# Batches written out, split tail loads, keys in another bank, shared rotary low parts, and a turned identity

**Profile.** The page is one execution under the profiler, slowest core; times in us unless marked ns, Lnnn a source line. Parts: engine busy times, 40 slices in busy tenths (PEclk is TensorE's granted clock), DMA queues, the critical chain, the costliest instruction groups (busy, mean ns, idle before and its releaser), DMA issues.

```text
span 963.7 us, 17672 instructions
## 1 busy us (share of the span) xinstructions
PE 885.1 (92%) x5104; PEld 498.8 (52%) x5104; DVE 668.4 (69%) x1051; ACT 684.6 (71%) x1114; POOL 632.6 (66%) x445
## 2 busy tenths in 40 slices
PE   6979859999999999999988975999999999999985
PEld 3537524444444444458774842444444444446874
DVE  0677747788887878764465873878878887885445
ACT  2553559999999999980333465999999999995132
POOL 0138846787778777872343984787787788777134
PEclk9799979999999999999998997999999999999998
DMA  9663699988888888893501569999888888889201
GB/s 256 175 240 83 153 219 159 166 159 168 166 164 158 169 166 164 158 168 124 191 25 34 120 158 210 169 159 169 166 164 158 168 164 163 161 171 158 86 1 44
DMA packets 422976, 145.87 MB, mean 151 GB/s; under 512 B 407996, under 2 KB 416016, under 8 KB 421904
## 3 DMA queue, kind: packets, MB, share of 16 engines
q1 hardware_dynamic: 422192, 142.91, 72.4%
q0 software_dynamic: 576, 2.10, 0.6%
q10 hardware_dynamic: 160, 0.26, 0.1%
HBM read 23.85 MB, written 7.60 MB: 33 GB/s over the span
## 4 chain that ended last, share of the span: by engine, by line
PE 66%; issue 15%; POOL 8%; DMA 4%; SPq 2%; DVE 2%; ACT 1%; POOLq 0%; ACTq 0%; DVEq 0%
PE Oa L1133 18%; PE Sa L1104 17%; PE Sb L1104 17%; POOL g_lo L455 3%; PE Ta L1115 3%; PE Tb L1115 3%; DMA PT_dma<-P_parts 2%; PE Ob L1143 1%; SPq L346 1%; PE Sb L1240 1%; PE Sa L1157 1%; SPq L329 1%; PE Sb L1157 1%; POOL turned L398 1%; POOL Wq_lo L380 1%
## 5 line engine op out<-in xcount | busy, mean ns | idle before, releaser
L426 POOL TENSOR_TENSOR P_parts<-probs,P_parts 128x768 f16<-128x768 f32 x256 | 417.3, 1647 | 140.3 <-ACT P_parts L479 140.3
L479 ACT ACTIVATE P_parts<-probs 128x768 f16<-128x768 f32 x256 | 202.6, 844 | 21.9 <-DMA PT_dma<-P_parts 21.9
L816 DVE TENSOR_REDUCE nmax<-Sa 128x1 f32<-128x1024 f32 x128 | 156.7, 1224 | 55.7 <-PE Sa L1104 54.8
L582 ACT ACTIVATE probs<-Sa,nmax,scales 128x1024 f32<-128x1024 f32 x128 | 154.1, 1204 | 48.4 <-DVE nmax L819 42.0
L1104 PE MATMUL Sa<-K_hi,Q_parts 128*128 128x512 f16 x512 | 155.4, 385 | 23.9 <-ACT probs L582 23.9
L1104 PE MATMUL Sb<-K_hi,Q_parts 128*128 128x512 f16 x512 | 154.3, 383 | 13.4 <-ACT probs L582 8.4
L816 DVE TENSOR_REDUCE nmax<-Sb 128x1 f32<-128x1024 f32 x128 | 156.1, 1220 | 12.0 <-PE Sb L1104 7.4
L582 ACT ACTIVATE probs<-Sb,nmax,scales 128x1024 f32<-128x1024 f32 x128 | 154.3, 1205 | 1.1 <-DVE nmax L819 1.1
L1133 PE MATMUL Oa<-PT_dma,V_hi 128*64 128x512 f16 x768 | 132.3, 385 | 0.0
L1104 PEld LDWEIGHTS Sa<-K_hi,Q_parts 128*128 (+1 forms) x512 | 40.1, 98 | 105.2 <-issue 45.3
L1104 PEld LDWEIGHTS Sb<-K_hi,Q_parts 128*128 (+1 forms) x512 | 42.9, 98 | 93.8 <-issue 39.0
(11 more groups left out here) (303 smaller groups left out, 1537.9 us busy)
## 6 DMA issues: line engine op xcount, KB each, us to landing
Q_parts<-turned_parts SPq DMA_DIRECT2D x64, 128.0 KB, 2.4
TT<-ternary SPq DMA_DIRECT2D x2, 2304.0 KB, 8.6
Q_parts<-Q_parts SPq DMA_DIRECT2D x16, 256.0 KB, 3.0
PT_dma<-P_parts SPq DMA_TRANSPOSE x256, 3.9
ternary<-tern SPq DMA_DIRECT2D x1, 2304.0 KB, 7.7
wo<-in_L_attn_w_o_dram SPq DMA_DIRECT2D x4, 512.0 KB, 8.6
xq<-in_L_attn_x_dram SPq DMA_DIRECT2D x2, 1024.0 KB, 12.6
wq_low<-Wq_lo SPq DMA_DIRECT2D x1, 2048.0 KB, 14.2
```

The source lines that it names most:

```text
L426: nc.gpsimd.tensor_tensor(P_parts[:, n % DEEP, 1, :], probs[n % DEEP][:, KP * P:S], P_parts[:, n % DEEP, 0, :], ALU.subtract).then_inc(par ...
L479: return nc.scalar.activation(o, i, ACT.Copy, scale=scale)
L582: nc.scalar.activation(probs[n % DEEP], SS[n % 2][:, :], ACT.Exp, bias=nmax[:, n % 4:n % 4 + 1], scale=score_down, accum_out=den[:, n // 8 ...
L816: nc.vector.tensor_reduce(nmax[:, n % 4:n % 4 + 1], SS[n % 2][:, :], AX.X, ALU.max, negate=True).then_inc(row_max, 1)
```

**Starting point.**

| what | before |
|---|---|
| median of three runs | 964.31 us (957.38 to 964.38) |
| profiled execution, its time | 965.38 us |
| profiled execution, its span | 963.7 us |
| TensorE busy | 885.1 us, 92% of the span |
| ScalarE / VectorE / GpSimd busy | 684.6 / 668.4 / 632.6 us |
| DMA moved | 145.87 MB, of it 142.91 MB on the queue of SyncE |
| chain that ended last | TensorE 66%, issue 15%, GpSimd 8%, DMA 4% |

**Computes.**

```python
# x: (2, 1024, 256); 16 heads, rotary part 64, content part 128, value part 128
c_kv = x @ w_dkv                       # (.., 64)
c_q = x @ w_dq                         # (.., 192)
k_r = apply_rope(x @ w_kr, cos, sin)   # one rotary key for all heads
k_n = c_kv @ w_uk
q_r = apply_rope(c_q @ w_qr, cos, sin)
q_n = c_q @ w_uq
v = c_kv @ w_uv
scores = einsum('bqhd,bkhd->bhqk', concat(q_r, q_n), concat(k_r, k_n)) / sqrt(64 + 128)
out = einsum('bhqk,bkhd->bqhd', softmax(scores), v)
x = layernorm(x + out.reshape(b, s, 16 * 128) @ w_o)
# feed-forward with ternary weights, hidden size 682
s = mean(abs(w)); wq = clip(round(w / s), -1, 1) * s       # for w1, w3, w2
x = layernorm(x + (silu(x @ w1q.T) * (x @ w3q.T)) @ w2q.T)
```

**Modification.**

- `for b in range(B)` in place of a hardware loop over the two batches on TensorE, VectorE, ScalarE and GpSimd.
- SyncE: the first pair's probability transposes come right after the rotary moves; the waits for those moves to land stand at that pair's tile 8 (TensorE's stand two tiles before the pair's end). The two 1 MB loads are cut in four pieces each, issued behind pairs 0, 1, 3 and 5.
- Keys: the projection of keys and latents goes to banks `Oa`/`Ob` (one tensor `OO`), the sum vectors to `Sa`; the key products change sign through `k_minus`, so that GpSimd does one addition over 64 rows where it did two operations of 32; VectorE does `cq_lo` and `cq_s` before the two `kturn` products and `K_lo`; TensorE waits for the keys before query tile 3 and not before tile 0.
- Rotary low parts: VectorE does that of j = 1 for groups 0 to 2, GpSimd the rest.
- In the attention loop of VectorE, the reciprocal comes behind the two maxima, and the copy of the row (`row_out`) ahead of `transposed_low`.
- TensorE turns the identity 24 times before the first weights; the mean's product stands at head 9 in place of 8; ScalarE's absolute sums come behind `weights_out`.
- The tail's output projection is issued in another order (`early`: pairs 0 to 6, `late`: pair 7).

```diff
 KD = KT - KP
-LSTEPS = 11
+LSTEPS = 12
+WARM = 24
 FULL = 2.0 ** 15
 EXP0, PT0, PTL0, PV0, OUT0, ROW0, Y0, STORED0, READ0 = 2, DEEP, 2, 2, 1, 1, 2, 1, 1
...
@@ -324,28 +325,39 @@
                         sp.dma_start(Q_parts[64:128, t, :, :], Q_parts[0:64, t + 1, :, :]).then_inc(lat_moved, 16)
                     sp.wait_ge(lat_moved, (b * 2 * GROUPS + 2 * g + 2) * 16)
                     for j in range(2):
-                        sp.wait_ge(rope_lo, b * 2 * GROUPS + 2 * g + j + 1)
+                        sp.wait_ge(rope_lo[j], b * GROUPS + g + 1)
                         for s in range(4):
                             sp.dma_start(Q_parts[32 * j:32 * j + 32, 4 * g + s, :, :],
                                          turned_parts[32 * s:32 * s + 32, j, :, :]).then_inc(turned_out[j], 16)
-                for j in range(2):
-                    sp.wait_ge(turned_out[j], (b + 1) * 64 * GROUPS)
-
-                sp.wait_ge(q_ps, (b + 1) * 4 * GROUPS)
-                sp.wait_ge(wq_out, 16)
-                sp.wait_ge(wvo_out, 16)
-                sp.dma_start(Wvo_lo[:, :, :].rearrange("p j d -> p (j d)").bitcast(F), wvo_low).then_inc(wvo_in, 16)
-                sp.dma_start(xr[:, :, :], x_v[b]).then_inc(xr_in, 16)
-
-                with sp.Fori(0, PAIRS) as p:
+
+                def pair_sp(p, first):
                     pair = p + b * PAIRS
                     for n in range(TILES):
+                        if first and n == 8:
+                            sp.wait_ge(lat_moved, (b + 1) * 32 * GROUPS)
+                            for j in range(2):
+                                sp.wait_ge(turned_out[j], (b + 1) * 64 * GROUPS)
                         if n % 8 == 0:
                             hold(sp, pv_done, PV0 + pair * 2 + n // 8 - 1)
                         hold(sp, part_lo, DEEP + pair * TILES + n + 1)
                         sp.dma_start_transpose(PT_dma[:, 1 - n // 8, n // 4 % 2, :, n % 4 * P:n % 4 * P + P],
                                                P_parts[:, n % 4, :, :].rearrange("p c k -> p (c k)")
                                                ).then_inc(part_in[n % 4], 16)
+
+                def prefetch(c):
+                    part = slice(2 * c, 2 * c + 2)
+                    sp.dma_start(Wvo_lo[:, part, :].rearrange("p j d -> p (j d)").bitcast(F),
+                                 wvo_low[:, 2 * c * D:(2 * c + 2) * D]).then_inc(wvo_in, 16)
+                    sp.dma_start(xr[:, part, :], x_v[b][:, part, :]).then_inc(xr_in, 16)
+
+                pair_sp(0, True)
+                sp.wait_ge(q_ps, (b + 1) * 4 * GROUPS)
+                sp.wait_ge(wq_out, 16)
+                sp.wait_ge(wvo_out, 16)
+                for c, end in enumerate((2, 4, 6, PAIRS)):
+                    prefetch(c)
+                    with sp.Fori(max(1, end - 2), end) as p:
+                        pair_sp(p, False)

                 sp.wait_ge(ff_out, 16)
                 sp.wait_ge(pt_ps, (b + 1) * TILES * PAIRS + PT0)
...
@@ -380,29 +392,28 @@
                     nc.gpsimd.tensor_tensor(Wq_lo[:, j::4, c, :], src, Wq_hi[:, j::4, c, :].bitcast(F),
                                             ALU.subtract).then_inc(qr_lo, 1)

-            with pool.Fori(0, B) as b:
+            for b in range(B):
                 nc.gpsimd.memset(ones_b[:, :], 1.0).then_inc(ones_ready, 1)
                 pool.wait_ge(lim_step, b * LSTEPS + 5)
                 nc.gpsimd.tensor_tensor(pow_of, pow_in, minus_half[:, 0:2], ALU.pow).then_inc(lim_pow, 1)
                 pool.wait_ge(k_mul, b * 3 + 3)
-                nc.gpsimd.tensor_tensor(kmul[0:32, :], kmul[0:32, :], kturn[0:32, :], ALU.subtract).then_inc(k_rot, 1)
-                nc.gpsimd.tensor_tensor(kmul[32:64, :], kmul[32:64, :], kturn[32:64, :], ALU.add).then_inc(k_rot, 1)
+                nc.gpsimd.tensor_tensor(kmul[0:64, :], kmul[0:64, :], kturn[0:64, :], ALU.add).then_inc(k_rot, 1)
                 pool.wait_ge(k_rot_hi, b + 1)
-                pool.wait_ge(k_rot, b * 2 + 2)
+                pool.wait_ge(k_rot, b + 1)
                 nc.gpsimd.tensor_tensor(K_lo[0:64, :], kmul[0:64, :], K_hi[0:64, :], ALU.subtract).then_inc(k_rot_lo, 1)
                 for g in range(GROUPS):
                     for j, op in enumerate((ALU.subtract, ALU.add)):
                         pool.wait_ge(rope_mul, b * 4 * GROUPS + 4 * g + j + 3)
                         if g >= 1:
-                            pool.wait_ge(rope_lo, b * 2 * GROUPS + 2 * g + j - 1)
+                            pool.wait_ge(rope_lo[j], b * GROUPS + g)
                         nc.gpsimd.tensor_tensor(turned[:, j, :], qmul[:, 2 * j, :], qmul[:, 2 * j + 1, :],
                                                 op).then_inc(rope_sum, 1)
-                    for j in range(2):
+                    for j in range(2 if g == GROUPS - 1 else 1):
                         if g >= 1:
                             pool.wait_ge(turned_out[j], b * 64 * GROUPS + 64 * g)
                         pool.wait_ge(rope_hi, b * 2 * GROUPS + 2 * g + j + 1)
                         nc.gpsimd.tensor_tensor(turned_parts[:, j, 1, :], turned[:, j, :], turned_parts[:, j, 0, :],
-                                                ALU.subtract).then_inc(rope_lo, 1)
+                                                ALU.subtract).then_inc(rope_lo[j], 1)

                 def widen(group, h):

...
                     return nc.scalar.activation(o, i, ACT.Identity, scale=up)

-                act_.wait_ge(kv_ps, b + 1)
-                act_.wait_ge(lim_step, b * LSTEPS + 7)
-                scaled(K_hi[64:128, :], Sa[64:128, :], k_up[64:128]).then_inc(k_lat_hi, 1)
                 act_.wait_ge(cqa_ps, b + 1)
                 act_.wait_ge(lim_step, b * LSTEPS + 8)
                 scaled(cq_hi[:, :], Sb[:, :], cq_up).then_inc(cq_hid, 1)
                 act_.wait_ge(cqb_ps, b + 1)
                 for n in range(2):
                     scaled(cq_s[:, n * HALF:(n + 1) * HALF], TS[n][:, :], cq_up).then_inc(cq_hid, 1)
-                act_.wait_ge(k_rot, b * 2 + 2)
+                act_.wait_ge(kv_ps, b + 1)
+                scaled(K_hi[64:128, :], OO[64:128, :], k_up[64:128]).then_inc(k_lat_hi, 1)
+                act_.wait_ge(k_rot, b + 1)
                 copy(K_hi[0:64, :], kmul[0:64, :]).then_inc(k_rot_hi, 1)

...
-                dve.wait_ge(lim_step, L0 + 11)
+                dve.wait_ge(lim_step, L0 + 12)
                 dve.wait_ge(kv_ps, b + 1)
-                for out_rows, in_rows, o, table in ((slice(0, 64), slice(0, 64), kmul, tcos),
-                                                    (slice(32, 64), slice(0, 32), kturn, tsin),
-                                                    (slice(0, 32), slice(32, 64), kturn, tsin)):
-                    nc.vector.scalar_tensor_tensor(o[out_rows, :], Sa[in_rows, :], k_up[in_rows], table[in_rows, :],
+
+                def key_product(out_rows, in_rows, o, up, table):
+                    nc.vector.scalar_tensor_tensor(o[out_rows, :], OO[in_rows, :], up[in_rows], table[in_rows, :],
                                                    ALU.mult, ALU.mult).then_inc(k_mul, 1)
-                dve.wait_ge(k_lat_hi, b + 1)
-                nc.vector.scalar_tensor_tensor(K_lo[64:128, :], Sa[64:128, :], k_up[64:128], K_hi[64:128, :], ALU.mult,
-                                               ALU.subtract).then_inc(k_lat_lo, 1)
+
+                key_product(slice(0, 64), slice(0, 64), kmul, k_up, tcos)
                 dve.wait_ge(cq_hid, b * 3 + 1)
                 nc.vector.scalar_tensor_tensor(cq_lo[:, :], Sb[:, :], cq_up, cq_hi[:, :].bitcast(F), ALU.mult,
                                                ALU.subtract).then_inc(cq_lod, 1)
@@ -787,6 +796,18 @@
                     low = cq_s[64:128, n * HALF:(n + 1) * HALF]
                     nc.vector.scalar_tensor_tensor(low, TS[n][64:128, :], cq_up[64:128], low.bitcast(F), ALU.mult,
                                                    ALU.subtract).then_inc(cq_lod, 1)
+                key_product(slice(32, 64), slice(0, 32), kturn, k_up, tsin)
+                key_product(slice(0, 32), slice(32, 64), kturn, k_minus, tsin)
+                dve.wait_ge(k_lat_hi, b + 1)
+                nc.vector.scalar_tensor_tensor(K_lo[64:128, :], OO[64:128, :], k_up[64:128], K_hi[64:128, :], ALU.mult,
+                                               ALU.subtract).then_inc(k_lat_lo, 1)
+
+                def rotary_parts_low(g):
+                    dve.wait_ge(rope_hi, b * 2 * GROUPS + 2 * g + 2)
+                    if g >= 1:
+                        dve.wait_ge(turned_out[1], b * 64 * GROUPS + 64 * g)
+                    nc.vector.tensor_tensor(turned_parts[:, 1, 1, :], turned[:, 1, :], turned_parts[:, 1, 0, :],
+                                            ALU.subtract).then_inc(rope_lo[1], 1)

                 def latents_low(g, i):
                     for n in range(2):
@@ -807,6 +828,8 @@
                 for g in range(GROUPS):
                     rotate(g)
```

(84 more changed lines are left out.)

44 lines of the change are left out of this document (13 added, 31 removed).

**Predicted.** Attention was taken as bound by TensorE (busy 19.84 of 20 us), with gains only around it. The terms, 17 + 6 - 2 + 4 + 1 - 3 = 23 us, gave 941 us, 8 times in 10 between 927 and 953.

**After the run.** Run time went down by 2.7%.

The kernel after takes 935.63 us (median of four runs, 935.26 to 937.47) where the kernel before takes 962.34 us (four runs, 957.38 to 964.38). The ratio is 0.9728, with a 95% interval of 0.9702 to 0.9755: 2.7% faster, 26.7 us by the medians. The profiled execution took 935.58 us, its span is 933.7 us, 30.0 us less than that of before; the medians differ less because the profiled execution of before was one of its slower runs.

The account below looks back on a forecast made before the run.

Parts of the forecast that it names:

- The hole at the start of attention: Start of each batch's attention: TensorE's 9.82 us idle falls to 2 or 3, slow restart goes; 8.5 us per batch, 17 in all.
- The price of the moved loads: Attention's full stretch, 0.07 of DMA time free: the 2 MB of loads moved there cost about 3 us of waits in all.
- The keys: Before the first query product: TensorE's 3.34 us wait for the keys' low part goes; about 3 us per batch, 6 in all.
- VectorE's share of the rotary low parts: Query stage: VectorE's extra rotary subtractions eat perhaps 1 us per batch of the keys' gain, 2 us in the sum.
- Turning the identity: Weight stage: turning it while loads are awaited raises TensorE's clock sooner; loads and ScalarE copies then bound the stage; 4 us.
- Written-out batches and the tail's order: Batch loops written out and the tail's output projection in a new order: 1 us gained together.
- The way to end slower: Attention: split loads hold back transposes, 8 us per batch; VectorE's work stretches 128 tile pairs, 26 us; about 980 us; slower: 0.02.

**Why the prediction was right, and where its steps missed.**

The main cause of the 26.7 us is the order in which SyncE issues its DMAs at the start of each batch's attention, together with the splitting of the two 1 MB loads. With only that in the kernel before, it took 944.95 us beside 964.43 us (ratio 0.9819, interval 0.9774 to 0.9864): two thirds of the whole gain by the ratios, 19.5 us by the medians. Taken out of the kernel after, it costs 18.4 us.

**The hole at the start of attention, forecast at 8.5 us per batch and 17 in all: right.** SyncE's new order alone, in the kernel before, shortened the stretch from the first scores to the first value product from 39.9 to 30.4 us in batch 0 and from 40.3 to 30.9 in batch 1, and TensorE's wait there fell from 9.82 to 2.53 us, as forecast (2 or 3 us). The chain is: a transpose issued behind 2 MB of loads lands late, the four probability buffers stay full, ScalarE waits (8.28 us in batch 0 before, 0.59 after), and TensorE with it. The Trainium skill, "DMA: Bandwidth & Descriptors", section "Two DMAs through the same engine are not ordered", says that within one queue of a DMA engine descriptors start in order. The traces agree with that, though the mere sharing of the DMA engines would look the same in them: with the loads in front the first transpose took 9.3 us from its issue to ScalarE's next write (109.86 to 119.18), with them behind it 4.7 us (108.74 to 113.39).

**The price of the moved loads, forecast at 3 us of waits: too high for the pieces, and far too low for whole loads.** I reasoned from the 0.07 of the DMA time that is free in the loop, an average. With pieces of 256 KB, attention behind the first value product took 289.4 us as before. With both loads whole behind pair 0 the kernel took 943.68 us, 8.1 us more than with the pieces: ScalarE waited 3.58 us at one place in batch 0 and 4.09 in batch 1, and TensorE restarted at the low clock (1.03 us for two matmuls of the scores, not 0.60). Four buffers covered the delay of two pieces and not that of 2 MB. So the splitting, which the sum did not price, is worth 8.1 of the 18.4 us that the whole old order costs.

**The keys, forecast at 6 us: the mechanism was right, the size too large.** TensorE's wait for the keys' low part before the first query product, 3.34 us in batch 0 and 3.30 in batch 1, is gone. With the keys' old order put back the kernel took 939.69 us, 4.1 us more by the median, with runs that overlap those of the kernel after. The trace with the old order has the first query product 3.7 us later behind the first turn of x in batch 0, but only 1.3 us later in batch 1. About 1.5 us per batch of an earlier query start are lost again in the stretch behind the first scores, which hangs on the rotary moves.

**VectorE's share of the rotary low parts, forecast at a cost of 2 us: the direction was right, the size too small.** With that work back on GpSimd the kernel took 930.35 us, 5.3 us less than with the sharing. VectorE does the part in its program order between the query groups; GpSimd then waits for it (1.22 us) before it may overwrite `turned`, and the maximum of the first scores stands behind it too (the first exponential starts 6.25 us behind the first scores with the sharing and 4.67 us without it). So the sharing sits on the path to the last rotary moves, behind which the first transposes are issued, and it takes back 1.7 to 2.5 us per batch of what the new order wins.

**Turning the identity, forecast at 4 us: wrong.** This is the step that failed. TensorE turned the identity matrix 24 times while it awaited the first weights, which was to raise its clock for the weight stage. Without the turns the kernel took 935.79 us, with them 935.63. Of seven traces with the turns, four have the stage's first head products (0.54 us a pair at the high clock, 0.90 at the low one) at the high clock and three still at the low one. In the trace of the kernel after, x is first turned 1.44 us earlier than without the turns, within the scatter of such traces, and 0.3 us of that are left at the first value product. I had taken the whole weight stage's low clock for its cold start. In the kernel before, the clock is high by head 6 and falls a second time behind the product for the mean of the absolute weights, where TensorE waits 0.90 us for ScalarE's sum: the granted clock is 0.54 between 30 and 40 us. The sum did not price the move of this product from head 8 to head 9 at all. With it back at head 8 TensorE waited 2.55 us, the clock fell to 0.55 in the same stretch, and the kernel took 938.72 us, 3.1 us more by the median, with runs that overlap. In the seven traces with the product at head 9, no fall stands behind it and x is first turned between 41.07 and 45.74 us; in the three with it at head 8, the clock falls behind it in each and x is first turned between 47.47 and 51.98 us. So the move brings x forward, but the exact size is not shown. The Trainium skill, "TensorE: Matmul & The Clock Gate", section "What's actually happening", says that the low clock is the default and activity releases it. The traces agree in that the head products start at 0.90 us in all three kernels without the turns and get to 0.54 us as TensorE stays busy.

**Written-out batches and the tail's order, forecast at 1 us: open.** The parts that were taken out one by one sum to 18.4 + 3.1 + 4.1 + 0.2 - 5.3 = 20.5 us by medians. The other 6 us lie somewhere in parts that were not tried by themselves (the written-out batches, GpSimd's single addition, the other banks, the order in the loop and the tail), in how the parts act on each other, and in the scatter of the medians. The traces speak against a large share of the tail: from the end of batch 1's attention to the end of the span it is 74.6 us before and 74.0 after. They place some of it in the query stage: from the first turn of x to the first query product in batch 0 it takes 18.5 us before, 13.2 after and 16.9 with the keys' old order put back, so 1.6 us of the 5.3 belong to parts not tried.

**The way to end slower, forecast at 980 us, did not come:** the pieces hold nothing back, and VectorE's reordered work left the loop of attention at its length (289.4 and 290.4 us, with 289.5 and 289.7 before).

So the forecast of 941 us, 5 us from the measured 935.6, is right in its largest term and partly lucky in its total. The identity's missing 4 us, the sharing's extra 3 us and the keys' missing 2 us nearly cancel against the unpriced mean (3 us), the loads that cost nothing in pieces (3 us) and a hole that cost a little more than forecast; the rest of the difference stays open.

**What to carry to other kernels.**

Look at the queue, not only at the bytes: a bulk load that nobody needs for nearly 300 us, issued just ahead of the transfers that free a small ring of buffers, stopped every engine behind the ring here. Issue the ring's transfers first, and cut the bulk load into pieces that the ring's depth can cover; putting it later without cutting it kept only about half of the gain (943.7 us, with 954.0 for the whole old order and 935.6 with the pieces).

Before work is moved to an engine that seems to have time, look at what stands behind it in that engine's program and who waits for its result: a subtraction of 1.3 to 1.6 us on VectorE cost more than the same one of 2.1 us on GpSimd.

For a low clock, find the idle time that it follows. Work moved in the middle of the stage, which cut a wait from 2.55 to 0.79 us, did more (3.1 us by the median) than the 4.5 us of turned identity at its start, which changed nothing measurable. And read more than one trace before a difference of a few us in such a stage is put down to an edit.

**What the runs showed of the hardware.**

The granted clock can read 1.00 while the matmuls run at the low rate. In the kernel before and in the one without the turned identity, the windows up to 22 us show a granted clock of 1.00, but the pairs of head products take 0.90 us until some way into the stage, as they do later at 0.50. At the start of a trace the durations are the better witness.

The length of the low-clock stretches differs between executions of the same instructions. Two traces have the weight stage of the kernel before. One has the first six heads at 0.90 us a pair, four more pairs at 0.90 us behind the mean, and x first turned at 51.98 us; the other has three heads and one pair at 0.90 us, and x at 47.47 us.

The kernel's scatter is smaller without the hole, but the hole is not its only source. The kernel after scatters over 2.2 us in four runs, and the kernel before over 10.3 us in 13 runs; with SyncE's whole old order put back the ten runs scatter over 12.9 us. But with the keys first, where the hole is gone, four runs scatter over 8.2 us. Restarts at the low clock behind long waits (1.03 us for two matmuls of the scores, not 0.60) may let a small delay grow; no run separates this.
